# The last MoE's norm, router, choice and scatters per unit of 512 tokens, beside the linear attention, and low-row feature products on 128 rows

## What was changed

The norm, router, choice, ranks and scatters of the last MoE become steps 15 to 25 of stage C's S lane, done for each unit of 512 tokens after its residual is written. The S lane's pace goes from 0.5 to 0.8 and it has 26 steps in place of 15. The expert table is built at the end of stage C, and stage D begins with its tiles. The feature products that read 16, 32 or 64 rows now read 128, with weights that are zero in the rows of others. `xc` and `sq` share tiles with P[7] and P[8], and `bR2` has two buffers in place of three. The diff, cut to its core:

```diff
-               ("mw1", 128, 128), ("mw2", 128, 128), ("maa", 128, 5), ("td", 128, 1), ("fa", 128, 1),
+               ("mw1", 128, 128), ("mw2", 128, 512), ("maa", 128, 5), ("td", 128, 1), ("fa", 128, 1),
...
-STEPS = {"E": 29, "L": 17, "I": 12, "S": 15}
-PACE = {"E": 0.8, "L": 0.9, "S": 0.5}
+STEPS = {"E": 29, "L": 17, "I": 12, "S": 26}
+PACE = {"E": 0.8, "L": 0.9, "S": 0.8}
+WRITTEN = 15
...
-            return (at["E"] < 9 or u < 3 or ("S", u - 3) in done) and (at["E"] < 21 or ("L", u - 1, 1) in done)
+            return (at["E"] < 9 or u < 3 or ("x", u - 3) in done) and (at["E"] < 21 or ("L", u - 1, 1) in done)
...
+        if name == "S" and at[name] == WRITTEN:
+            done.add(("x", *lanes[name][0]))
...
-    xc, sq = sb([128, 512]), sb([128, 512])
     P = [sb([128, 512]) for _ in range(10)]
+    xc, sq = P[7], P[8]
...
-                rr = slice(32 * f, 32 * f + 32)
                 pe.wait_ge(e_act, u, "mi")
-                one(u, f"m{f}", w["mw2"][rr, :], P[3][rr, :])
+                one(u, f"m{f}", w["mw2"][:, f * 128:f * 128 + 128], P[3])
             elif s == 9:
...
-                one(u, "wa", w["waw1"], P[5], slice(0, 112))
+                one(u, "wa", w["waw1"], P[5])
...
-                one(u, "kk", w["kw2"][0:16, :], P[9][0:16, :])
                 pe.wait_ge(e_act, u, "9b")
-                one(u, "s0", w["waw2"][64:80, :], P[8][64:80, :])
-                one(u, "s1", w["waw2"][96:112, :], P[8][96:112, :])
-                one(u, "s2", w["kw2"][32:48, :], P[9][32:48, :])
+                pe.wait_ge(zero, "c")
+                one(u, "kk", w["kw2"][:, 0:128], P[9])
+                one(u, "s0", w["waw2"][:, 128:256], P[8])
+                one(u, "s1", w["waw2"][:, 256:384], P[8])
+                one(u, "s2", w["kw2"][:, 128:256], P[9])
             elif s == 14:
-                one(u, "dw", w["waw2"][0:64, :], P[8][0:64, :])
...
+            elif s == 15:
+                k = misc.take("rm", u)
+                pe.wait_ge(s_dve, u, "x")
+                pe.wait_ge(*misc.free("rm", u))
+                pe.e.matmul(ps[:, k, :], w["mean"], xT[:, u * 512:u * 512 + 512], start=True,
+                            stop=True).then_inc(*r_pe(u, "mean"))
+            elif s == 16:
+                k = misc.take("rv", u)
+                pe.wait_ge(r_act, u, "sq")
+                pe.wait_ge(*misc.free("rv", u))
+                pe.e.matmul(ps[:, k, :], w["mean"], fin[1], start=True, stop=True).then_inc(*r_pe(u, "var"))
+            elif s == 18:
+                k = misc.take("rl", u)
+                pe.wait_ge(r_dve, u, "xn")
+                pe.wait_ge(*misc.free("rl", u))
+                for j in range(4):
+                    out = ps[:, k, j * 8:j * 8 + 8]
+                    pe.e.matmul(out, fin[2][:, j * 128:j * 128 + 128], w["cw"], start=(j == 0), stop=False,
+                                skip_group_check=True)
+                    m = pe.e.matmul(out, w["ones"], w["cbias"], start=False, stop=True, skip_group_check=True)
+                m.then_inc(*r_pe(u, "logit"))
+                k = misc.take("rt", u)
+                pe.wait_ge(*misc.free("rt", u))
+                for j in range(4):
+                    m = pe.e.transpose(ps[:, k, j * 128:j * 128 + 128], fin[2][:, j * 128:j * 128 + 128], w["ident"])
+                m.then_inc(*r_pe(u, "turned"))
+            elif s == 22:
+                k = misc.take("rk", u)
+                pe.wait_ge(r_dve, u, "prior")
+                pe.wait_ge(*misc.free("rk", u))
+                pe.e.matmul(ps[:, k, 0:32], w["before"], many.rearrange("p e j -> p (e j)"), start=True, stop=False,
+                            skip_group_check=True)
+                pe.e.matmul(ps[:, k, 0:32], w["ones"], prior.rearrange("p e j -> p (e j)"), start=False, stop=True,
+                            skip_group_check=True).then_inc(*r_pe(u, "rank"))
...
+            elif s == 15:
+                tbl(NLE)
+                act.wait_ge(r_dve, u, "xc")
+                act.e.activation(fin[1], fin[0], ACT.Square).then_inc(*r_act(u, "sq"))
+            elif s == 16:
+                tbl(NLE)
+                k = misc.at.get(("rv", u), 0)
+                act.wait_ge(r_pe, u, "var")
+                act.e.activation(fin[1], ps[:, k, :], ACT.Ln, bias=w["eps"]).then_inc(*r_act(u, "ln"))
+                misc.give(("rv", u), r_act, u, "ln")
+                act.wait_ge(r_act, u, "ln")
+                act.e.activation(fin[1], fin[1], ACT.Exp, scale=-0.5).then_inc(*r_act(u, "rs"))
+            elif s == 18:
+                k = misc.at.get(("rl", u), 0)
+                act.wait_ge(r_pe, u, "logit")
+                act.e.activation(sc, ps[:, k, 0:32].rearrange("p (j e) -> p j e", e=8), ACT.Exp,
+                                 scale=-1.0).then_inc(*r_act(u, "sc"))
+                misc.give(("rl", u), r_act, u, "sc")
+                k = misc.at.get(("rt", u), 0)
+                act.wait_ge(r_pe, u, "turned")
+                if u:
+                    act.wait_ge(scattered[(u - 1) % 2], u - 1)
+                act.e.activation(row[:, 0, :, 0:128], by(ps[:, k, :], 128), ACT.Copy).then_inc(*r_act(u, "row"))
+                misc.give(("rt", u), r_act, u, "row")
+            elif s == 21:
+                act.wait_ge(r_dve, u, "diff")
+                act.e.activation(tmp[:, :, 4:5], tmp[:, :, 3:4], ACT.Exp).then_inc(*r_act(u, "exp"))
...
+            elif s == 15:
+                dve.wait_ge(r_pe, u, "mean")
+                dve.e.tensor_tensor(A, xT[:, u * 512:u * 512 + 512], ps[:, misc.at.get(("rm", u), 0), :],
+                                    ALU.subtract).then_inc(*r_dve(u, "xc"))
+                misc.give(("rm", u), r_dve, u, "xc")
+            elif s == 17:
+                dve.wait_ge(r_act, u, "rs")
+                dve.e.tensor_tensor(Cf, A, Bf, ALU.mult).then_inc(*r_dve(u, "xn"))
+            elif s == 19:
+                dve.wait_ge(r_act, u, "sc")
+                dve.e.tensor_scalar(sc, sc, 1.0, None, ALU.add).then_inc(*r_dve(u, "sc1"))
+                dve.wait_ge(r_dve, u, "sc1")
+                dve.e.reciprocal(sc, sc).then_inc(*r_dve(u, "sc2"))
+                dve.wait_ge(r_dve, u, "sc2")
+                dve.e.tensor_tensor(sc, sc, each(w["wealth"]), ALU.mult).then_inc(*r_dve(u, "sc3"))
+                dve.wait_ge(r_dve, u, "sc3")
...
+            elif s == 21:
+                flat = lambda v: v.rearrange("p e j -> p (e j)")
+                dve.wait_ge(r_dve, u, "hot", 1)
+                dve.e.tensor_tensor(many, r[:, :, 0:8].rearrange("p j e -> p e j"),
+                                    r[:, :, 8:16].rearrange("p j e -> p e j"), ALU.add).then_inc(*r_dve(u, "many"))
+                dve.wait_ge(r_dve, u, "many")
+                dve.e.tensor_tensor_scan(flat(upto), w["reset4"], flat(many), 0.0, ALU.mult,
+                                         ALU.add).then_inc(*r_dve(u, "upto"))
+                dve.wait_ge(r_dve, u, "upto")
+                dve.e.tensor_tensor(prior, upto, many, ALU.subtract).then_inc(*r_dve(u, "own" if u else "prior"))
+                if u:
+                    dve.wait_ge(r_dve, u, "own")
+                    dve.e.tensor_tensor(prior, prior, run.rearrange("p (e j) -> p e j", j=1).broadcast_to([128, 8, 4]),
+                                        ALU.add).then_inc(*r_dve(u, "prior"))
+                    dve.wait_ge(r_dve, u, "prior")
+                    dve.e.tensor_tensor(run, run, upto[:, :, 3], ALU.add).then_inc(*r_dve(u, "run"))
+                else:
+                    dve.e.tensor_copy(run, upto[:, :, 3]).then_inc(*r_dve(u, "run"))
+            elif s == 22:
+                dve.wait_ge(r_pe, u, "rank")
+                dve.e.tensor_tensor(slot, by(ps[:, misc.at.get(("rk", u), 0), 0:32], 4), by(w["base4"], 4),
+                                    ALU.add).then_inc(*r_dve(u, "slot"))
+                misc.give(("rk", u), r_dve, u, "slot")
+            elif s == 23:
...
+            elif s >= 24:
+                k = s - 24
+                dve.wait_ge(r_dve, u, "slot")
+                if u:
+                    dve.wait_ge(scattered[(u - 1) % 2], u - 1)
+                if k:
+                    dve.wait_ge(r_dve, u, "dest", 0)
+                dve.e.tensor_tensor(part, r[:, :, 8 * k:8 * k + 8], slot.rearrange("p e j -> p j e"),
+                                    ALU.mult).then_inc(*r_dve(u, "part", k))
+                dve.wait_ge(r_dve, u, "part", k)
+                dve.e.tensor_reduce(dest[:, k, :], part, AX.X, ALU.add).then_inc(*r_dve(u, "dest", k))
+                dve.wait_ge(r_dve, u, "dest", k)
+                dve.e.tensor_copy(index[:, k, :], dest[:, k, :])
+                dve.e.tensor_copy(row[:, k, :, 128].bitcast(U32),
+                                  w["place"][:, k * 64 + 4 * u:k * 64 + 4 * u + 4].bitcast(U32))
+                dve.e.tensor_copy(row[:, k, :, 129], r[:, :, 16 + k]).then_inc(*r_dve(u, "index", k))
+
...
+        def best(u, i, src, hot):
```

(195 more changed lines are left out.)

174 lines of the change are left out of this document (24 added, 150 removed), and 2 rows, old and new, of the table out.

## What the kernel has to compute

```python
def _L1_ffn_ref(hidden_states, conf_w, conf_b, gate_w, up_w, down_w, wealth):
    E, K = (8, 2)
    x = hidden_states                      # layernorm of the residual
    confidences = sigmoid(einsum('bsh,eh->bse', x, conf_w) + conf_b)
    bids = confidences * wealth
    top_bids, selected_experts = jax.lax.top_k(bids, K)
    routing_weights = softmax(top_bids, axis=-1)
    combine = sum(one_hot(selected_experts, E) * routing_weights[..., None], axis=2)
    def ffn(gw, uw, dw):
        return einsum('bsi,hi->bsh', silu(x @ gw.T) * (x @ uw.T), dw)
    expert_out = jax.vmap(ffn)(gate_w, up_w, down_w)
    return einsum('ebsh,bse->bsh', expert_out, combine)
```

```python
mix_in = tanh((x + xx * time_maa_x) @ time_maa_w1)                # 4 groups of 32
mix = einsum('btfd,fdc->fbtc', mix_in.reshape(B, T, 4, 32), time_maa_w2)
w  = -softplus(-(time_decay + tanh(xwa @ time_decay_w1) @ time_decay_w2)) - 0.5   # 64
kk = k + tanh(xk @ time_kkk_w1) @ time_kkk_w2                     # 16
a  = sigmoid(time_aaaaa + xwa @ time_aaa_w1 @ time_aaa_w2)        # 16; ma and mk2 alike
```

## Where the time went without the edit

| what | value |
|---|---|
| median of 3 runs | 4359.16 us (4351.54 to 4371.4) |
| profiled execution | 4342.89 us, span 4341.1 us |
| TensorE busy | 3528.9 us, 81% |
| VectorE busy | 2754.9 us, 63% |
| ScalarE busy | 1883.0 us, 43% |
| GpSimd busy | 853.1 us, 20% |
| mean granted TensorE clock | 0.858 of full |
| chain that ended last | TensorE 53%, VectorE 23%, ScalarE 11%, GpSimd 5% |

### Its profile

The page is one execution under the profiler, slowest core; times in us unless marked ns, Lnnn a source line. Parts: engine busy times, 40 slices in busy tenths (PEclk is TensorE's granted clock), DMA queues, the critical chain, the costliest instruction groups (busy, mean ns, idle before and its releaser), DMA issues.

```text
span 4341.1 us, 68796 instructions
## 1 busy us (share of the span) xinstructions
PE 3528.9 (81%) x27994; PEld 2453.9 (57%) x27994; DVE 2754.9 (63%) x4962; ACT 1883.0 (43%) x3101; POOL 853.1 (20%) x890
## 2 busy tenths in 40 slices
PE   7999999974488889758888888888888887619995
PEld 4555555632255555425666666666666675417874
DVE  4657666623388898756777676666666664326775
ACT  3444444341388788624333343333333322105662
POOL 0003000002312122221111111111111100564553
PEclk8989999985799999869988888888887888659997
DMA  9997000001112221010000000000000000116666
GB/s 167 161 159 208 1 1 2 2 13 53 48 52 68 67 69 50 22 46 1 1 1 1 1 1 1 1 1 1 1 1 1 1 2 6 34 45 229 225 218 187
DMA packets 208108, 233.19 MB, mean 54 GB/s; under 512 B 12189, under 2 KB 182303, under 8 KB 201392
## 3 DMA queue, kind: packets, MB, share of 16 engines
q1 hardware_dynamic: 193712, 203.34, 19.7%
q0 software_dynamic: 14080, 25.45, 1.8%
HBM read 135.91 MB, written 96.48 MB: 54 GB/s over the span
## 4 chain that ended last, share of the span: by engine, by line
PE 53%; DVE 23%; ACT 11%; issue 6%; POOL 5%; DMA 2%; SPq 1%; DVEq 0%; POOLq 0%; ACTq 0%
DVE t L2005 5%; PE ps L1479 5%; PE ps L1537 5%; PE ps L133 4%; PE ps L135 3%; PE ps L134 3%; PE ps L1569 3%; PE ps L1575 3%; POOL sorted L2663 3%; PE ps L1578 2%; DVE t L476 2%; PE ps L851 2%; PE ps L332 2%; ACT t L978 2%; ACT t L976 1%
## 5 line engine op out<-in xcount | busy, mean ns | idle before, releaser
L2005 DVE COPY_PREDICATED t<-t,ps 128x512 f32<-128x512 uint32 x384 | 348.9, 909 | 245.0 <-PE ps L1537 238.4
L1810 ACT ACTIVATE t<-ps 128x512 f32<-128x512 f32 (+1 forms) x256 | 138.9, 543 | 596.7 <-PE ps L1578 478.0
L476 DVE TENSOR_REDUCE t<-ps 128x2 f32<-128x512 f32 (+1 forms) x512 | 260.7, 551 | 128.2 <-PE ps L291 128.1
L1569 PE MATMUL ps<-t 128*128 128x128 f32 x1280 | 253.5, 328 | 87.7 <-ACT t L1810 33.0
L415 ACT ACTIVATE t<-ps 128x768 f32<-128x768 f32 x256 | 207.4, 810 | 258.5 <-PE ps L320 257.9
L133 PE MATMUL ps<-t 128*128 128x512 f32 (+1 forms) x660 | 280.6, 425 | 43.0 <-DVE t L502 26.1
L1479 PE MATMUL ps<-t 128*128 128x512 f32 (+5 forms) x608 | 289.2, 649 | 20.4 <-DVE t L1873 5.6
L1569 PEld LDWEIGHTS ps<-t 128*128 128x128 f32 x1280 | 200.6, 218 | 181.8 <-issue 82.4
L1537 PE MATMUL ps<-t 64*128 64x128 f32 x3072 | 262.4, 318 | 26.0 <-DVE t L1977 25.7
L1575 PE MATMUL ps<-t 128*128 128x128 f32 x1024 | 234.0, 328 | 59.1 <-DVE t L2050 59.1
L1537 PEld LDWEIGHTS ps<-t 64*128 64x128 f32 x3072 | 223.0, 219 | 93.8 <-issue 82.8
(11 more groups left out here) (403 smaller groups left out, 8651.2 us busy)
## 6 DMA issues: line engine op xcount, KB each, us to landing
t<-experts SPq DMA_DIRECT2D x39, 1536.0 KB, 6.9
sorted<-t SPq DMA_DIRECT2D x4, 10855.0 KB, 146.7
t<-in_wP SPq DMA_DIRECT2D x92, 320.5 KB, 3.4
experts<-t SPq DMA_DIRECT2D x8, 1536.0 KB, 6.2
t<-sorted SPq DMA_DIRECT2D x39, 260.0 KB, 6.0
t<-answers SPq DMA_DIRECT2D x16, 512.0 KB, 6.5
t<-in_wE SPq DMA_DIRECT2D x8, 768.0 KB, 8.1
paired<-t SPq DMA_DIRECT2D x1, 6026.0 KB, 47.7
```

The costliest lines, as they stand in the source:

```text
L476: m = dve.e.tensor_reduce(nmf[:, z, blk * 16 + 4 * g + i0:blk * 16 + 4 * g + i0 + 2], ps[:, k:k + 2, a0:a1], AX.X, ALU.max, negate=True)
L1569: m = pe.e.matmul(ps[:, b, h * 128:h * 128 + 128], xt[h], R[:, y, h, :], start=True, stop=True)
L2005: dve.e.copy_predicated(out, msk.bitcast(U32), src).then_inc(*i_dve(k, "lev", li))
```

## A guess before measuring

The emptied stretch was taken to lie wholly on the path that sets the end, and TensorE to bound the linear attention. 4359 us less 220 plus 120 gave 4259, predicted as 4260 us, range 4180 to 4335.

## On the chip

Faster: a run takes 2.7% less time than it did.

The changed kernel takes 4236.72 us (median of 4 runs, 4217.86 to 4258.15) beside 4355.35 us for the kernel before; the ratio is 0.9728, with a 95% interval of 0.9663 to 0.9794: faster by 118.6 us.

A forecast was written before the change was run, and what follows sets the result against it.

The forecast's parts named there:

- What stays at the end: Between linear attention and the MoE's first tile: of 260.2 us about 40 stay for the last unit's routing, 220 go.
- The growth of the linear attention: Linear attention, taking in the other fifteen units' routing: 8 us longer a unit, 120 us for fifteen.
- TensorE's 4.5 us and half of VectorE's, 5 us: Price of a unit's routing in the linear attention: both charged, less a little falling into idle time, 8 us.
- TensorE's added work: Linear attention: a unit's 16 router products, two mean products and transposes, about 4.5 us at this stage's clock.
- The way to a slower kernel: Linear attention: nothing overlaps and scatters hold up GpSimd's level products, some 400 us added, about 4540 us; chance of slower 0.05.
- no time of its own, and only a chance of a better clock: Linear attention's feature products on 128 rows: they keep their 512 columns, so no time was charged for the wider form.

## Afterwards

### Why the prediction came out, and where it did not

**The main cause.** The kernel became 118.6 us faster (4355.35 to 4236.72) because the last MoE's routing, which stood alone between the linear attention and the MoE's tiles, now runs beside the linear attention. From the last residual write to the first tile's transpose took 260.2 us before and 36.0 us after: 224.2 us less. The linear attention gives some 106 us of it back. With the routing moved and the nine feature products on their few rows as before, the kernel took 4227.4 us; with the wide products alone and the routing in its old place, 4309.6 us. The move by itself is enough for the outcome.

**What stays at the end.** The prediction kept 40 us of the stretch for the last unit's own routing, from single operations, eight scatters and the landing. Measured: 36.0 us, of which the scatters are 10.2 us (10 predicted) and landing and first tile 6.1 us (6 predicted). This step held.

**The growth of the linear attention.** It was put at 8 us a unit, 120 us in all: TensorE's added products and half of VectorE's added time as waiting. The total held (106 us by the medians; 154 us in the profiled execution, the slowest of four, and 113 us in that of the kernel with the few-row products). Its make-up did not, so that the total held is in part luck. The step that failed is "TensorE's 4.5 us and half of VectorE's, 5 us" as the whole price of a unit: it charged the scatters nothing beyond the last unit, and no change of the clock. Without the scatters the kernel took 4176.4 us, 60 us less, of which about 8 lie at the end and some 50 in the linear attention. Leaving out the choice and the ranks too took another 84 us off (4092.0 us), about 10 of them at the end. In the linear attention they hold only 96 us of VectorE's time, yet in the profiled executions they cost 81 us: 24 us of TensorE standing idle, 10.7 us of rank products, and 47 us for the same TensorE work at a granted clock of 0.88 in place of 0.92. Norm, router products and transposes cost least: added with the new pace to the kernel with wide products, they lengthened the linear attention from 1747.7 us (247.3 to the first residual write, 1500.4 from there) to 1792.5 us (231.1 and 1561.4), 45 us. On the other side, TensorE's added work was charged too high. It was put at 4.5 us a unit, 67 us for fifteen; with the routing moved and the nine products on their few rows, TensorE is busy only 32 us more (1479.7 to 1511.7) at a clock that rose from 0.83 to 0.87, and idle 81 us more (309.3 to 390.7).

**The way to a slower kernel.** It named the scatters as holding GpSimd's level products up, 10 us a unit. The scatters did cost 3.5 us a unit, by another path: no wait for GpSimd shows in this stage, but TensorE stops in the middle of runs of small products around the scatters, 26.1 us in 45 stops, which are gone without scatters. Its idle time falls by only 18.0 us then; the same products take 50.8 us less, at a clock of 0.88 for 0.85. What stops TensorE isn't settled. Late blocks of instructions are not it as far as the trace shows: the instruction queue moved 98 blocks of 16 KB in the stage with the scatters and without, of at most 1.45 and 1.47 us each, and in 39 of the 46 stops no block was in flight. The Trainium skill (Runtime: NRT & Kernel Launch, Instruction fetch mechanics) says that each sequencer fetches its next block of instructions by a DMA queue of its own, a cost that is mostly hidden; this trace agrees.

**The products on 128 rows.** The prediction gave the wide form "no time of its own, and only a chance of a better clock". Alone it took 41 us off (0.9898, 0.9856 to 0.9941): the granted clock in the linear attention rose from 0.83 to 0.90, and TensorE needed 86 us less for the same number of products, of which 46 us came back as idle time. Why more rows raise the clock is not shown. Beside norm and router it still took 35.5 us off (4127.5 to 4092.0). Beside the choice it took off nothing (4170.1 us with few rows, 4176.4 us with 128), nor in the whole change (4227.4 and 4236.7 us). So the gains of the change's two halves do not add up. (Two products that had written 112 and 48 rows write 128 in all these kernels but the one before; what they do alone was not tried.) With the choice TensorE is idle for 22 to 24 us more in either form; in the wide form the clock fell with that from 0.92 to 0.88, in the narrow one it stayed at 0.89. That the added waiting is what takes the clock down is argued from these numbers; a kernel with the same waiting and nothing else was not tried. The wide form also gave something up: 16-row products at different rows, issued one behind the other, had run over each other, 0.24 us each where 128-row products took 0.50 us. The Trainium skill (TensorEngine Tiling (Array Packing), Key Properties) has different tiles of the array working in parallel, and this trace agrees.

**Not isolated.** The S lane's quicker pace and new order came with the routing: TensorE's wait before the two products of the output's head sum (line 1662) is 41.7 us over fifteen units after the change, the same without choice and scatters, and 1.3 us at this place in the kernel before. With 13.8 us before the mean product and 21.4 us before the router products that is 76.9 us, nearly as much as TensorE's added idle time of 80.5 us. Whether another pace takes it back was not tried.

### What to carry to other kernels

A serial stretch of small operations can be worth moving beside a stage in which TensorE is over 80% busy: here 224 us went and about half came back. Price the moved work not by its busy time but by the idle TensorE that it causes and by the clock of everything around it; here 96 us of tiny VectorE operations, with 10.7 us of rank products, cost 84 us with the wide products and 43 us with the narrow ones. And two changes that both gain alone need not add up: the wide products gained 41 us alone and nothing beside the whole routing, and the granted clock is where their gain had been.

### What the runs showed that had not been expected

- Wide products with zero rows beat narrow ones when put in alone: same columns, same count, 41 us less, by the granted clock (0.83 to 0.90).
- Software scatters of 520 bytes a row, at 6 GB/s and a DMA share of 0.02, cost this stage some 50 us, with wide products and with narrow ones: 18 to 19 us of idle TensorE, and the same products at a clock of 0.85 to 0.87 in place of 0.88 to 0.89.
- The kernel's runs spread over 40 us (4217.86 to 4258.15) where the kernel with the wide products alone spread over 4 us (4307.03 to 4310.94); the slowest of the four had the lowest mean clock, 0.882 beside 0.889 to 0.896.
